# Reordered prologue, weight loads reordered, and a last FFN tile summed in PSUM, in a macaron layer on 8 cores

**Profile.** One profiled execution on the slowest core, in us unless ns is written; L12 is line 12 of the kernel. 1 busy time (PEld: TensorE's weight loads), 2 busy tenths in 40 slices (PEclk: granted clock), 3 DMA queues, 4 the chain that ended last, 5 costly groups with the idle time before them and its releaser, 6 DMA issues.

```text
span 365.4 us, 8506 instructions; the slowest of 8 cores (364.5 to 365.4 us)
## 1 busy us (share of the span) xinstructions
PE 341.3 (93%) x2749; PEld 163.4 (45%) x2792; DVE 246.3 (67%) x437; ACT 190.0 (52%) x371; POOL 204.2 (56%) x158
## 2 busy tenths in 40 slices
PE   4597899899999999999999999999999999999995
PEld 3454644344443444444444444445444444445442
DVE  3986587478777664578759675488456564685886
ACT  1885355445671476748700456758802667544450
POOL 3796169828188269766362065954480565930293
PEclk9999999999999999999999999999999999999999
DMA  6999999999444034432494022225344131324147
GB/s 175 285 200 162 147 145 167 171 148 222 150 79 96 2 73 109 111 58 59 118 225 150 0 45 57 60 44 90 60 114 172 31 57 32 74 44 174 31 80 294
DMA packets 79371, 41.23 MB, mean 113 GB/s; under 512 B 60384, under 2 KB 74976, under 8 KB 79328
## 3 DMA queue, kind: packets, MB, share of 16 engines
q1 hardware_dynamic: 63680, 28.72, 35.2%
q0 software_dynamic: 15504, 11.70, 21.9%
q10 hardware_dynamic: 144, 0.26, 0.2%
HBM read 26.16 MB, written 8.39 MB: 95 GB/s over the span
## 4 chain that ended last, share of the span: by engine, by line
PE 77%; DMA 10%; DVE 5%; issue 3%; POOL 3%; ACT 1%; DVEq 0%; SPq 0%; POOLq 0%; ACTq 0%
PE D L370 20%; PE D L392 15%; PE D L422 13%; PE D L411 13%; PE D L403 12%; DMA wqk<-w_qk 8%; POOL x_sb L1029 2%; DMA x_sb<-x_in 2%; DVE x_sb L832 1%; POOL stage L1024 1%; PE SS L443 1%; PE PVt L443 1%; DVE x_sb L850 1%; DVE ws L890 1%; PE PVt L465 1%
## 5 line engine op out<-in xcount | busy, mean ns | idle before, releaser
L1029 POOL TENSOR_TENSOR x_sb<-x_sb,bias_sb 128x1024 f32<-128x1024 f32 x32 | 75.2, 2352 | 21.1 <-ACT stage L672 17.6
L1024 POOL TENSOR_SCALAR stage<-x_sb,negm,rstd 128x1024 bf16<-128x1024 f32 x40 | 47.6, 1192 | 55.3 <-ACT rstd L651 55.1
L1044 POOL TENSOR_TENSOR P<-P,smr 128x512 bf16<-128x512 bf16 x32 | 33.3, 1042 | 67.7 <-DVE smr L921 67.7
L422 PE MATMUL D<-wv,ln2t 128*128 128x512 bf16 x251 | 59.4, 379 | 0.4 <-issue 0.2
L403 PE MATMUL D<-ln2t,wqk 128*128 128x512 bf16 x230 | 55.7, 379 | 1.9 <-DMA wqk<-w_qk 1.1
L411 PE MATMUL D<-ln2t,wqk 128*128 128x512 bf16 x232 | 55.2, 380 | 1.3 <-issue 1.3
L392 PE MATMUL D<-wo,qT 128*128 128x512 bf16 x248 | 54.8, 379 | 1.5 <-issue 0.7
L736 ACT CAST qT<-D 128x512 bf16<-128x512 f32 x32 | 18.5, 577 | 54.7 <-PE D L403 50.0
L392 PEld LDWEIGHTS D<-wo,qT 128*128 128x128 bf16 x256 | 24.8, 98 | 30.0 <-issue 0.5
L422 PEld LDWEIGHTS D<-wv,ln2t 128*128 128x128 bf16 x256 | 24.7, 98 | 29.4
L743 ACT CAST kT<-D 128x512 bf16<-128x512 f32 x32 | 18.7, 585 | 35.7 <-PE D L411 34.5
(11 more groups left out here) (121 smaller groups left out, 467.6 us busy)
## 6 DMA issues: line engine op xcount, KB each, us to landing
y_out<-x_sb SPq DMA_DIRECT2D x15, 512.0 KB, 3.1
x_sb<-x_in SPq DMA_DIRECT2D x10, 512.0 KB, 10.6
wqk<-w_qk POOLq DMA_DIRECT2D x4, 1024.0 KB, 23.1
x_sb<-x_in POOLq DMA_DIRECT2D x6, 512.0 KB, 5.9
wv<-w_v POOLq DMA_DIRECT2D x2, 1024.0 KB, 20.9
wo<-w_out POOLq DMA_DIRECT2D x4, 512.0 KB, 21.4
bias_sb<-bias_in SPq DMA_DIRECT2D x1, 512.0 KB, 9.0
PT<-P SPq DMA_TRANSPOSE x32, 2.5
```

The lines of the kernel that those rows point to most:

```text
L422: mm = te.matmul(bank(d), ln2t[:, i, i4 * 128:i4 * 128 + 128], wv[:, i, half * 512:half * 512 + 512], start=i == 0, stop=i == 7)
L1024: g.tensor_scalar(stage[:, k % 3, :], xs(t), negm[:, m:m + 1], rstd[:, m:m + 1], ADD, MULT).then_inc(s_n[which], 1)
L1029: g.tensor_tensor(xs(t), xs(t), bias_sb[:], ADD).then_inc(s_b1 if which == "n1" else s_b3, 1)
L1044: g.tensor_tensor(p3, p3, smr[:, u % 2].unsqueeze(2).broadcast_to((128, 8, 64)), MULT).then_inc(s_pn, 1)
```

**Timings so far.**

- time, median of 3 runs: 368.04 us
- profiled execution: 366.9 us
- its span (slowest core; the eight lie between 364.5 and 365.4): 365.4 us
- TensorE matmul busy: 341.3 us, 93%
- VectorE / ScalarE / GpSimd busy: 246.3 / 190.0 / 204.2 us
- chain that ended last: TensorE 77%, DMA 10%, VectorE 5%, issue 3%, GpSimd 3%
- TensorE in 40 slices, tenths: 4597899899999999999999999999999999999995
- DMA in 40 slices, tenths: 6999999999444034432494022225344131324147

**Task.**

```python
# x: (8, 2048, 1024) float32
x = x + 0.5 * ffn(layernorm(x))      # first FFN ("f1", its norm "n1")
x = x + attn(layernorm(x))           # attention (norm "n2")
x = x + 0.5 * ffn(layernorm(x))      # second FFN ("f2", norm "n3")

# ffn: W_real, W_imag (512 x 512) are unfolded from two small factors each
out_real = x_real @ W_real.T - x_imag @ W_imag.T + bias_real
out_imag = x_real @ W_imag.T + x_imag @ W_real.T + bias_imag

# attn: 16 heads of 64, chunks of 64 tokens
out_local = softmax(mask(q @ k.T * SCALE)) @ v                 # inside a chunk
cross = sigmoid(q . cum_k * SCALE)                             # sums of the chunk means before
out = out_local + cross * cum_v * 0.5
out @ W_out
```

**Patch.** In the prologue the piece s of tile 3 comes ahead of the turn of the second n2 tile, and the turn of n2 tile 2 ahead of the q half piece of 1. ScalarE squares and scales n2 tile 2 ahead of its copy of turned tile 1, and VectorE takes the copy of turned tile 0. The first piece waits for ws alone. GpSimd issues the loads as wqk 0, the small constants, wqk 1, wv 0, wqk 2, wqk 3, wv 1; the prefix matrices are loaded after the last quarter of wo, and the prefix sums wait for them. The last FFN tile (f2, 15) adds the products of piece s to the PSUM banks of r and i, the second in two halves of 256 columns, so VectorE adds each part once and the store goes in three pieces.

```diff
@@ -125,7 +128,7 @@
 
 
 PRO = [("T", 0), ("T", 1), ("F", 0), ("S", 0), ("T", 2), ("F", 1), ("S", 1), ("T", 3), ("F", 2),
-       ("S", 2), ("L", 0), ("F", 3), ("L", 1), ("S", 3), ("q", 0), ("k", 0), ("q", 1), ("L", 2),
+       ("S", 2), ("L", 0), ("F", 3), ("S", 3), ("L", 1), ("q", 0), ("k", 0), ("L", 2), ("q", 1),
        ("L", 3), ("k", 1)]
 TURNS = [d for d in PRO if d[0] in "TL"]
 TURN_AT = {d: k for k, d in enumerate(TURNS)}
...
@@ -370,7 +374,28 @@
                     mm = te.matmul(bank(d), lhs[:, at + i, :], w[:, i, :], start=i == 0, stop=i == 3)
                 mm.then_inc(s_piece, 1)
 
+            def last_tile(kind, t):
+
+                wait_turned(kind, t)
+                lhs = lnf[:, RING_AT[kind, t] % RING]
+                for what, (w, at), c0, c1 in (("r", (ws, 4), 0, 512), ("i", (wd, 0), 0, 256),
+                                              ("s", (wd, 0), 256, 512)):
+                    d = (kind, t, what)
+                    empty_bank(d)
+                    for i in range(4):
+                        te.matmul(bank(d)[:, 0:c1 - c0], lhs[:, at + i, :], w[:, i, c0:c1],
+                                  start=i == 0, stop=False)
+                    if what == "r":
+                        te.wait_ge(s_xp, XP_AT[kind, t])
+                    for i in range(4):
+                        mm = te.matmul(bank(d)[:, 0:c1 - c0], lhs[:, 8 + i, :], wr[:, i, c0:c1],
+                                       start=False, stop=i == 3)
+                    mm.then_inc(s_piece, 1)
+
             def ffn_tile(kind, t):
+                if (kind, t) == ("f2", NT - 1):
+                    last_tile(kind, t)
+                    return
                 wait_turned(kind, t)
                 ffn_piece(kind, t, "r")
                 ffn_piece(kind, t, "i")
...
@@ -534,16 +560,20 @@
 
             for what, t in PRO:
                 if what in "qk":
-                    te.wait_ge(s_la, 2)
+                    te.wait_ge(s_le, 1)
+                    te.wait_ge(s_la, 1)
                     qk_half(what, t, 0)
                     continue
                 if what == "F":
                     te.wait_ge(s_te, t + 1)
                     if t == 0:
 
-                        te.wait_ge(s_wd, 4)
+                        te.wait_ge(s_wd, 3)
                         te.wait_ge(s_wr, 4)
                     ffn_piece("f1", t, "r")
+                    if t == 0:
+
+                        te.wait_ge(s_wd, 4)
                     ffn_piece("f1", t, "i")
                     continue
                 if what == "S":
...
@@ -574,7 +604,7 @@
 
             for b in range(NB):
                 if b == 0:
-                    te.wait_ge(s_le, 2)
+                    te.wait_ge(s_le, 3)
                     te.wait_ge(s_cst, 16)
                 else:
                     for t in range(4 * b, 4 * b + 4):
...
@@ -701,9 +731,8 @@
             normalise("n2", 0)
             turned(3)
             normalise("n2", 1)
-            turned_ln2(0)
+            normalise("n2", 2)
             turned_ln2(1)
-            normalise("n2", 2)
             scale_of("n2", 3).then_inc(s_rv, 1)
 
             for b in range(NB):
...
@@ -787,7 +816,7 @@
                 for which, t in LATE[b]:
                     normalise(which, t)
             sc.wait_ge(s_last, 2)
-            sc.dma_start(out=y_out[1920:2048, 512:1024], in_=xs(15)[:, 512:1024]).then_inc(s_y[15], 16)
+            sc.dma_start(out=y_out[1920:2048, 512:768], in_=xs(15)[:, 512:768]).then_inc(s_y[15], 16)
 
         @block.vector
         def _(v):
...
@@ -846,11 +875,15 @@
                     v.scalar_tensor_tensor(x2, both, 1.0, x2, MULT, ADD,
                                            accum_out=msum[:, 16 + t:17 + t]).then_inc(s_add, 1)
                     mean_of("n2", t)
-                elif t < NT - 1:
+                else:
                     v.tensor_tensor(x2, both, x2, ADD).then_inc(s_add, 1)
-                else:
-                    for h in range(2):
-                        v.tensor_tensor(x2[:, h], bank(d), x2[:, h], ADD).then_inc(s_last, 1)
+
+            def add_last(kind, t):
+                v.wait_ge(s_b3, t + 1)
+                for what, c0, c1 in (("r", 0, 512), ("i", 512, 768), ("s", 768, 1024)):
+                    v.wait_ge(s_piece, PIECE_AT[kind, t, what] + 1)
+                    v.tensor_tensor(xs(t)[:, c0:c1], bank((kind, t, what))[:, 0:c1 - c0],
+                                    xs(t)[:, c0:c1], ADD).then_inc(s_last, 1)
 
             def add_out(t):
                 v.wait_ge(s_piece, PIECE_AT["w", t, 1] + 1)
...
@@ -894,6 +927,8 @@
             stats_in(2)
             stats_in(3)
             for t in range(NS):
+                if t == 3:
+                    turned(0)
                 add_parts("f1", t)
                 add_both("f1", t)
 
...
@@ -995,6 +1030,9 @@
                         stats_in(OUT_ST[b][t])
                     add_out(t)
                 for kind, t in FFN_D[b]:
+                    if (kind, t) == ("f2", NT - 1):
+                        add_last(kind, t)
+                        continue
                     add_parts(kind, t)
                     add_both(kind, t)
 
...
@@ -1003,6 +1041,11 @@
             def load_qk(i):
                 o = i * 256
                 g.dma_start(out=wqk[:, :, :, o:o + 256], in_=w_qk[i]).then_inc(s_wl[i], 16)
+
+            def load_cst(c0, c1):
+
+                g.dma_start(out=cst[:, c0:c1], in_=cst_in[:, c0:c1]).then_inc(
+                    s_cst if c0 == 0 else s_cpre, 16)
 
             def load_v(i):
                 o = i * 512
...
@@ -1052,25 +1095,26 @@
             g.wait_ge(s_g, 16)
             expand(g, 4, 4).then_inc(s_gy, 1)
             load_qk(0)
+            load_cst(0, C_PRE)
             shift_scale("n1", 0)
             g.wait_ge(s_bias, 16)
             g.tensor_scalar(bias_sb[:], bias_sb[:], 0.5, 1.0, MULT, MULT).then_inc(s_half, 1)
             shift_scale("n1", 1)
-            g.dma_start(out=cst[:], in_=cst_in).then_inc(s_cst, 16)
             g.wait_ge(s_half, 1)
             add_bias("n1", 0)
-            load_v(0)
+            load_qk(1)
             shift_scale("n1", 2)
-            load_qk(1)
             add_bias("n1", 1)
             add_bias("n1", 2)
             shift_scale("n2", 0)
             add_bias("n1", 3)
             shift_scale("n2", 1)
+            load_v(0)
+            shift_scale("n2", 2)
             load_qk(2)
-            shift_scale("n2", 2)
+            load_qk(3)
             load_v(1)
-            load_qk(3)
+
             def load_x(t):
                 g.dma_start(out=xs(t), in_=x_in[t * 128:t * 128 + 128, :]).then_inc(s_xl[t], 16)
 
...
@@ -1085,6 +1129,8 @@
 
                     if b == 0 and 1 <= f < 5:
                         load_wo(f - 1)
+                    if b == 0 and f == 4:
+                        load_cst(C_PRE, C_END)
                     if b == 0 and f == 7:
                         load_x(8)
                     if b == 1 and f in (2, 4):
...
@@ -1208,8 +1254,11 @@
                 store(t)
             sync.wait_ge(s_last, 1)
             sync.dma_start(out=y_out[1920:2048, 0:512], in_=xs(15)[:, 0:512]).then_inc(s_y[15], 16)
+            sync.wait_ge(s_last, 3)
+            sync.dma_start(out=y_out[1920:2048, 768:1024],
+                           in_=xs(15)[:, 768:1024]).then_inc(s_y[15], 16)
             for t in range(NT):
-                sync.wait_ge(s_y[t], 16 if t < NT - 1 else 32)
+                sync.wait_ge(s_y[t], 16 if t < NT - 1 else 48)
 
     return nc
 
```

More of the change, by code:

```diff
@@ L84 @@
             ADDED["w", _d[1]] = _ad
+    elif _d[:2] == ("f2", NT - 1):
+        pass
     elif _d[2] == "r":
@@ L324, in build_program @@
         s_wo, s_cst, s_bias, s_g = sem("s_wo"), sem("s_cst"), sem("s_bias"), sem("s_g")
+        s_cpre = sem("s_cpre")
         a_step, d_step, g_step = Steps(sem("a_step")), Steps(sem("d_step")), Steps(sem("g_step"))
@@ L471, in prefix_sums @@
                 te.wait_ge(s_chv, b + 1)
+                te.wait_ge(s_cpre, 16)
                 te.matmul(PVt[:, 256:512], pre[:, b * 128:b * 128 + 128], chv[:],
```

**Effect.** The kernel now needs 3.3% more time.

The changed kernel took 381.38 us (median of 4 runs) beside 367.81 us of the kernel before; the ratio is 1.0329, 95% interval 1.0232 to 1.0425. The prediction was 367.5 us, 364.8 to 369.7. Ratios here leave disturbed runs out, medians count them, so a median can lie off its ratio.

A forecast was written before the change was run, and what follows sets the result against it. TensorE, busy 93% of the span, was taken as the bound, so its waits counted: -1.2 - 1.1 + 2.7 - 0.6 = -0.2 us, plus some slack used up, gave 367.5 us, 8 times in 10 between 364.8 and 369.7.

The forecast's parts named there:

- The prologue: Before the first attention block: tile 3's piece s put first starts at 29.3 us, second half pieces near 37.6, gaining 1.2 us.
- Loading wqk's last quarter ahead of wv's second half: Weight loads: the last quarter of wqk comes in time, so TensorE's 1.1 us wait for it is gained.
- forecast ways to a slower end: At the prefix sums: matrices landing as late as 88.7 us, giving 370.5 us; slower by over 1% had chance 0.07.
- The matrices of the prefix sums, loaded last: Behind wo's last quarter: they land at about 86.0 us, sums are due at 83.3, TensorE waits about 2.7 us.
- the forecast's worst case: At the prefix sums: matrices land at 88.7 us, the latest landing seen; the wait is 5.4 us, the time 370.5 us.
- the bytes ahead stay the same: Loads ahead of the prefix matrices: their bytes are unchanged, so the matrices were expected at about 86.0 us.
- The end: Last FFN tile: one add of 256 columns (0.4 us) follows TensorE's work, so the last add ends about 0.6 us sooner.
- The sum: Whole kernel: -1.2 - 1.1 + 2.7 - 0.6 = -0.2 us, with some slack used up, giving 367.5 us.
- slack: Behind the wait at the prefix sums: the other engines use up some slack, part of reaching 367.5 us; no separate size.

**Why the prediction was wrong.**

**The main cause: among the loads of the attention's weights, the second half of wv was put behind the last quarter of wqk; the transposes of P (the softmax's probabilities) fell behind while it passed, and met the loads of x.** With that half put back ahead of wqk's last quarter, and everything else changed, the kernel took 370.06 us instead of 381.38 (ratios to the kernel before 1.0062 and 1.0329). It works in two steps.

First step, the packets. GpSimd's loads (q0) and SyncE's transposes (q1) share 16 DMA engines. The stretch 58 to 62 us by queue (packets, MB, their time as a share of 16 engines), first of the kernel before, where wqk's last quarter was under way, then of the changed one, where it was wv's second half:

```profile
q0 software_dynamic: 882, 0.45, 86.7%
q1 hardware_dynamic: 889, 0.22, 49.5%
```

```profile
q0 software_dynamic: 572, 0.57, 91.1%
q1 hardware_dynamic: 572, 0.14, 36.7%
```

In both, the two queues moved nearly the same number of packets, though their sizes differ: 0.45 MB / 882 makes 510 bytes for wqk, 0.57 MB / 572 makes 1,000 bytes for wv, and a packet of the transposes has about 250. The bytes of both queues together stayed alike (171 and 177 GB/s). So while wv's rows, twice as long, passed, the transposes got two thirds of the turns.

That the engines take turns packet by packet is also what the Trainium skill states (page "DMA: Bandwidth & Descriptors", section "Queues, rings and completion order"); the counts of 572 and 572 agree with it, if the packets that the profile counts are the page's, which no run here shows. Beside the loads of x the counts are not equal (111 and 509, below).

From 62 to 68 us the same two kernels moved:

```profile
q0 software_dynamic: 1451, 0.73, 90.1%
q1 hardware_dynamic: 1444, 0.35, 45.8%
```

```profile
q0 software_dynamic: 878, 0.57, 89.0%
q1 hardware_dynamic: 881, 0.22, 47.1%
```

The counts are again equal, but here the length of the rows is only part of the loss: a packet of q0 had 650 bytes on average instead of 500, yet took 97 ns instead of 60 (its share of 16 engines and 6 us), and both queues together moved 134 GB/s instead of 181. Why is open.

Before, wv's second half landed at 58 us (issued at 35.4, 22.6 us to landing), when the first transpose of P was 8 us old. Now it landed at 69 (34.8 + 34.0), in the middle of them. From 58 to 68 us q1 moved 2189 to 2348 packets on the eight cores before, 1424 to 1642 after the change, and 2087 to 2357 with the one pair put back. On the slowest core 880 packets of 250 bytes are missing, 0.2 MB, over one and a half transposes of P of 128 KB.

Second step, the collision. Before, the last of wo and all but the last two transposes of that stretch were through at about 87 us, and most of the loads of x for tiles 8 to 11, issued from 84 us on, came behind them. After the change five transposes were left at that time on the slowest core, one of lnf (the normalised tile of an FFN) and four of P, and both kinds became slow: loads of x took 14.9 to 18.7 us instead of 5.6 to 7.0, transposes of P up to 22.1 instead of 11.7. TensorE waited 3.1 and 5.6 us for P and then ran the output product at half clock in part, 2.9 us more. With the loads of x held until the transposes were through, and the order left as changed, the kernel took 371.46 us (ratio 1.0078) and no core waited for P, though q1 had lagged again from 58 to 68 us (1235 to 1788 packets). So the lag alone costs little; it costs where it meets the loads of x.

The steps of the prediction one by one:

- *The prologue (the work on tiles 0 to 3 ahead of the first attention block) gains 1.2 us, because tile 3's piece s comes earlier.* The mechanism was right, the size not. On the slowest core piece s started 1.9 us earlier and the statistics behind it came 1.2 us sooner (33.91 instead of 35.12 us), but VectorE's normalisation of that tile took 1.21 us instead of 0.81, on all eight cores; so the second half pieces started at 38.04 instead of 38.85, 0.8 us. With the loads of wqk and wv in the old order, the prologue and the last tile as changed, the normalisation took 0.81 again, so the new order of the loads costs this too; by what way is not shown. By itself the gain is worth nothing here: with the prologue and the last tile alone the ratio was 1.0012, because TensorE then waits longer for the second and the last quarter of wqk, 1.7 to 3.6 us in all instead of 0.3 to 1.8. The loads' landing sets the time there, not the start of the work.
- *Loading wqk's last quarter ahead of wv's second half gains 1.1 us.* The wait did go. What failed is that the move was priced only by when each weight lands for TensorE; what the same queue does to other traffic on the same engines was left out. This is the step that made the range wrong: no term for the transposes stood in the sum, and none of the forecast ways to a slower end named them. In its place stood 8.7 us of waiting for P and 2.9 us of a slower output product.
- *The matrices of the prefix sums, loaded last, land at about 86.0 us, and TensorE waits 2.7 us.* Right in kind: the waits were 0.7 to 5.4 us over the eight cores. On the slowest it was 5.4, as in the forecast's worst case, and by luck, since both its ends lie 0.7 us later (89.4 and 84.0 instead of 88.7 and 83.3). The matrices landed at 89.4 because "the bytes ahead stay the same" did not fix the time: wo's quarters took 22.8 to 24.5 us instead of 19.7 to 22.2. But this was not the cause of the loss: with the matrices loaded early and the rest changed, the kernel still took 381.8 us (ratio 1.0333). The deferral alone, on the kernel before, cost 1.2% (0.5 to 2.0), and 0.6 to 0.7% is what stayed with it when either all the loads of wqk and wv or the one pair were in the old order.
- *The end gains 0.6 us, since VectorE has one short add left after the last product.* Right: from the start of the last tile's products to the end of the last add it took 4.61 us before (358.27 to 362.88) and 4.16 after (373.56 to 377.72), and to the end of the span 7.13 and 6.44.
- *The sum.* Its terms give 367.8 us from 368.04; the step down to 367.5, put down to slack, has no row.

What stays open is, first, why a packet takes so long in the collision. That the two kinds run side by side is not enough, for they did so before as well. From 88 to 92 us, before and after:

```profile
q0 software_dynamic: 189, 0.70, 75.6%
q1 hardware_dynamic: 867, 0.21, 42.9%
```

```profile
q0 software_dynamic: 111, 0.40, 78.9%
q1 hardware_dynamic: 509, 0.12, 46.9%
```

Here a packet of q0, a row of x, took 256 ns before and 455 after, one of q1 32 and 59 ns. Second, why the cores differ: all eight had fallen behind by 68 us and all waited for P, yet the spans go from 368.4 to 380.0 us. Cores 0, 4 and 6 moved 216 to 228 GB/s from 85 to 97 us, the other five 120 to 159, but this does not sort them: core 2, with 159 GB/s, waited 1.0 us for P and ended at 369.1, core 6, with 219, waited 4.6 us and ended at 369.8. Whether the first pair alone, wqk's second quarter ahead of wv's first half, costs anything was not tried.

**What to carry to other kernels.**

A load's place in a queue can be paid by everyone on the same DMA engines: before moving one, look at what else is under way while it passes, and at the length of its rows, for where two queues move equal numbers of packets, as here beside the weights (572 and 572), the longer packets take more of the engines. Here it paid to pass the load with long rows before the small packets of the transposes began in earnest, and not to issue the next large loads into a backlog of transposes. When the work ahead of a load starts sooner but the load's landing stays, the gain turns into a longer wait for the load.

**What the runs showed of the hardware that was not expected.**

- Two loaded queues of one core moved the same number of packets beside the loads of the weights: 882 and 889, 572 and 572, 878 and 881 (62 to 68 us after the change), though the sizes differ by two and four. Beside the loads of x they did not: 189 and 867, 111 and 509 (88 to 92 us before and after).
- From 85 to 97 us the engines moved 236 GB/s before and 127 after the change, with transposes and loads of x on both occasions; transposes almost alone (86 to 91 us, with x held) moved 2768 packets, 0.67 MB, in about 4 us.
- After 10 us in which TensorE worked 1.3, its granted clock was 0.50 over the next 5 us of full work, and 0.90 over the 5 after.
- With a lag alike on all cores (1424 to 1642 packets of q1 from 58 to 68 us), the eight cores of one execution took 368.4 to 380.0 us.
- The same normalisation of a tile on VectorE took 0.81 us on all eight cores before, 1.20 to 1.22 after the change, and 0.81 with the loads of wqk and wv in the old order and the matrices early.
